# Turned copies of x1 and c1: even duos copied by POOL, odd duos by transfers into one tile each, and half stores

## The chip, the cores and the metric

The kernel runs on one core of one Trainium2 chip. The metric is the device time of one launch in microseconds (us), the median of the runs.

## The reference

Two convolution layers in float32 on 32 images of 16 channels, 256 by 256:

```python
# layer 0
y   = conv3x3(x, conv_w)                       # 16 -> 16 channels, no bias
h   = relu(einsum('bchw,kc->bkhw', y, w1) + b1)    # 16 -> 128
x1  = x + einsum('bkhw,ck->bchw', h, w2) + b2      # 128 -> 16
# layer 1
c1  = relu(conv3x3(x1, d1) + e1)
out = conv3x3(c1, d2) + e2 + x1
```

## The kernel before, in words

**Tiling.** The images are stacked into tall columns of rows (PER_STRIPE images per stripe, 258 rows each), four stripes side by side, two images beside each other in a row of COLS = 512 columns. A block is 8 rows of every stripe; there are BLOCKS = 129. A duo is two neighbouring rows of a stripe with their 16 channels, so 32 partitions (QUAD); four duos fill the 128 partitions of a tile and four slots (STRIPES) of 512 columns stand behind one another in it, so a tile [128, 4, 512] of float32 is one block. A 3x3 convolution of two output rows needs four input rows, that is two neighbouring duos, and a matmul reads 64 neighbouring partitions (HALF). Half the pairs of duos are neighbours in the tile as it is written (x1_sb, c1_sb); for the others the kernel keeps a second, "turned" copy (x1_turned, c1_turned), in which the even duos (partitions 0 to 31 and 96 to 127) are the same and the odd duos (partitions 32 to 95) are moved by two slots: slots 2 and 3 hold the block's own slots 0 and 1, and slots 0 and 1 hold slots 2 and 3 of the block before.

**Order of the work.** The order is written out by hand: `rounds` (L129) runs `step(n)` for n from 0 to BLOCKS + LAG - 1 on every engine, and the steps are unrolled. On PE (L316) a step has eight segments. Each begins with one convolution or update and ends with `hidden(n, i)` (L295), the eight matmuls from y to the hidden layer for one eighth of a block:

- segment 1: `update(n-2, 2)` and `update(n-2, 3)`, the matmuls from the hidden layer back to 16 channels
- segment 2: `conv0_(0)` of block n; segment 3: `conv2_(n-4, 1)`; segment 4: `conv0_(1)` of block n
- segment 5: `update(n-1, 0)` and `update(n-1, 1)`; segment 6: `conv1_(n-2, 0)`
- segment 7: `conv2_(n-3, 0)`; segment 8: `conv1_(n-2, 1)`

`hidden(n, 8)` is the first that works on block n, and waits for y_copied (L301); `hidden(n+1, 1)` to `hidden(n+1, 7)` do the rest of the block. The eight PSUM banks are four pairs that rotate by segment (`seg_pair`, L43); `emptied` (L264) lists which engine must have read a pair before PE writes into it.

**y.** y is split into a high and a low float32r part. For each half of a block ACT casts the bank into ya (`high`, L375), DVE subtracts to y_low (`low`, L425), ACT casts ya into yb (`high_b`, L379). Then SP issues the eight transfers of `copy_low` (L149), 16 partitions each, that put y_low beside the high part in ya and yb.

**x1 and c1.** DVE writes x1_sb (`add_update`, L430), a ring of three, from the update's banks and xr_sb, to which POOL has added the bias (L205, its only work in a step). ACT writes c1_sb (`relu_c1`, L384), two tiles. DVE writes out_sb in two halves (`add_x1`, L438).

**SP's queue.** SP issues every transfer of a step, in this order (`step`, L161): once x1 of block n-2 is ready the four transfers of `turn` (L155; L157 the two parts of the even duos, L158 the odd duos' slots 0 and 1, L159 the odd duos' slots 2 and 3, which go into the other turned tile for the next block), then the load of xr; after the first half of conv0 the load of x_sb[0] for block n+1; after the second half of out_sb the store (L147); after the second half of conv0 the load of x_sb[1]; after y_low and yb `copy_low`; after c1 of block n-2 the four transfers of its `turn`. Each of x1_turned and c1_turned has two tiles. PE waits for x1_copied before `conv1_(n-2, 0)` (L345) and for c1_copied before both halves of conv2 (L330, L350).

Of the kernel before, what the change touches and what calls it, by code (L numbers as in the profile page):

```python
# [7 lines left out]
SIDE = 2  # L8
COLS = SIDE * W
P = 128  # L10
# [37 lines left out]
def build_program(nc, xs, xr, conv0_w, conv1_w, conv2_w, mix1_w, mix2_w, mix1_b, x1_b, c1_b, out_b,  # L48
# [3 lines left out]
    with ExitStack() as ctx:  # L52
# [34 lines left out]
        x1_sb = [sbuf(f"x1_sb{i}", [P, STRIPES, COLS]) for i in range(X1_RING)]  # L87
        x1_turned = [sbuf(f"x1_turned{i}", [P, STRIPES, COLS]) for i in range(2)]
        c1_sb = [sbuf(f"c1_sb{i}", [P, STRIPES, COLS]) for i in range(2)]
        c1_turned = [sbuf(f"c1_turned{i}", [P, STRIPES, COLS]) for i in range(2)]  # L90
        out_sb = sbuf("out_sb", [P, STRIPES, COLS])
# [5 lines left out]
        xr_loaded = [sem(f"xr_loaded{i}") for i in range(2)]  # L97
        stored = sem("stored")
        cleared = sem("cleared")
# [11 lines left out]
        xb_ready = sem("xb_ready")  # L111
        x1_ready = sem("x1_ready")
        x1_copied = sem("x1_copied")
        conv1_done = sem("conv1_done")
        c1_ready = sem("c1_ready")
        c1_copied = sem("c1_copied")
        conv2_done = sem("conv2_done")
        out_ready = sem("out_ready")

        LOADS = 10  # L120
        Y_COPIES, TURN = 16 * 8, 16 * 4
        block = ctx.enter_context(nc.Block())
# [10 lines left out]
        odd_duos = slice(QUAD, 3 * QUAD)  # L133
        even_duos = (slice(0, QUAD), slice(3 * QUAD, P))

        @block.sync
        def _(sp):
            def load_x(n, q):
                sp.dma_start(x_sb[q][:].rearrange("p d w -> p (d w)"), xs[bass.ds((2 * n + q) * P, P), :]
                             ).then_inc(x_loaded[q], 16)  # L140

            def load_xr(n):
                sp.dma_start(xr_sb[n % 2][:].rearrange("p s w -> p (s w)"), xr[bass.ds(n * P, P), :]
                             ).then_inc(xr_loaded[n % 2], 16)

            def store(n):
                sp.dma_start(out[bass.ds(n * P, P), :], out_sb[:].rearrange("p s w -> p (s w)")).then_inc(stored, 16)  # L147

            def copy_low(n):  # L149
                for c in range(4):  # L150
                    first, second = slice(QUAD * c, QUAD * c + CH), slice(QUAD * c + CH, QUAD * (c + 1))
                    sp.dma_start(ya[n % 2][second].bitcast(f32), y_low[first].bitcast(f32)).then_inc(y_copied, 16)  # L152
                    sp.dma_start(yb[n % 2][first].bitcast(f32), y_low[second].bitcast(f32)).then_inc(y_copied, 16)  # L153

            def turn(here, to, after, done):  # L155
                for part in even_duos:
                    sp.dma_start(to[part], here[part]).then_inc(done, 16)  # L157
                sp.dma_start(to[odd_duos, 2:4, :], here[odd_duos, 0:2, :]).then_inc(done, 16)  # L158
                sp.dma_start(after[odd_duos, 0:2, :], here[odd_duos, 2:4, :]).then_inc(done, 16)  # L159

            def step(n):  # L161
                if exists(n - 2):
                    sp.wait_ge(x1_ready, 4 * (n - 2) + 4)
                    turn(x1_sb[(n - 2) % X1_RING], x1_turned[n % 2], x1_turned[(n + 1) % 2], x1_copied)
                    if exists(n):
                        load_xr(n)
                if exists(n + 1):
                    sp.wait_ge(conv0_done, 2 * n + 1)
                    load_x(n + 1, 0)
                if exists(n - 4):  # L170
                    sp.wait_ge(out_ready, 2 * (n - 4) + 2)
# [22 lines left out]
            sp.wait_ge(stored, 16 * BLOCKS)  # L194

        @block.gpsimd
        def _(pool):
            for tile in (*x1_turned, *c1_turned):
                nc.gpsimd.memset(tile[:], 0.0).then_inc(cleared, 1)

            def step(n):
                if exists(n):
                    pool.wait_ge(xr_loaded[n % 2], 16 * (n // 2) + 16)
                    for k in range(2):
                        nc.gpsimd.tensor_scalar(xr_sb[n % 2][:, k::2, :], xr_sb[n % 2][:, k::2, :],  # L205
                                                x1_bias_at[:, 2 * n + k:2 * n + k + 1], None, ALU.add
                                                ).then_inc(xb_ready, 1)

            pool.wait_ge(tables_ready, 2)
# [3 lines left out]
        def _(pe):  # L213
# [20 lines left out]
            def conv1_(n, k, pair):  # L234

                for step in range(3):
                    for q in range(2):
                        for d, tile in enumerate((x1_turned[n % 2], x1_sb[n % X1_RING])):
                            for u in range(2):
# [4 lines left out]
            def conv2_(n, k, pair):  # L244

                for step in range(3):
                    for u in range(2):
                        for d, (tile, at) in enumerate(((c1_sb[n % 2], k), (c1_turned[(n + k) % 2], 1 - k))):
                            for q in range(2):
# [14 lines left out]
            def emptied(n, i):  # L264
# [8 lines left out]
                if i == 3 and exists(n - 4):  # L273
                    pe.wait_ge(out_ready, 2 * (n - 4) + 2)
                if i == 4 and exists(n):
                    pe.wait_ge(y_hi, 2 * n + 2)
                    pe.wait_ge(y_lo, 2 * n + 2)
                if i == 5 and exists(n - 1):
                    pe.wait_ge(x1_ready, 4 * (n - 1) + 2)
# [36 lines left out]
            def step(n):  # L316
# [39 lines left out]
                if n == 0:  # L356
                    pe.wait_ge(weights_loaded, 16 * LOADS)
                    pe.wait_ge(mix1_split, 2)
                    pe.wait_ge(cleared, 4)
                hidden(n, 8)  # L360
# [5 lines left out]
        def _(act):  # L366
# [22 lines left out]
            def step(n):  # L389
# [4 lines left out]
                if exists(n):  # L394
                    high_b(n, 0)
                relu_hidden(n, 3)
                if exists(n):
                    high(n, 1, seg_pair(4))
                relu_hidden(n, 4)
                if exists(n):  # L400
                    high_b(n, 1)
                relu_hidden(n, 5)
# [13 lines left out]
        def _(dve):  # L416
# [29 lines left out]
            def step(n):  # L446
# [4 lines left out]
                if exists(n):  # L451
                    low(n, 0, seg_pair(2))
                relu_hidden(n, 2)
                if exists(n - 4):
                    add_x1(n - 4, 1, seg_pair(3))
                relu_hidden(n, 3)
                if exists(n):
                    low(n, 1, seg_pair(4))
                relu_hidden(n, 4)
# [106 lines left out]
```

## Time and profile before

| | us |
|---|---|
| median of 3 runs | 3998.91 |
| lowest, highest | 3985.33, 4013.44 |
| profiled execution, its own time | 3986.92 |
| its span | 3985.1 |

All views below are of that one profiled execution. PE is TensorE's matmuls, PEld its weight loads, DVE is VectorE, ACT ScalarE, POOL GpSimd, SP SyncE and SPq its issuing of transfers. L312 is line 312 of the kernel. A tile is named without its number and digits, so x_sb stands for x_sb and x1_sb, x_turned for x1_turned, c_turned for c1_turned. Busy time of PE is modelled at its ends. An entry such as "A <- B" in a table of waits is idle time of A that ended when B finished.

### The profile page before, as it was taken

What the parts mean: (1) busy time and instruction counts of PE and PEld (TensorE: products, weight loads), DVE (VectorE), ACT (ScalarE), POOL (GpSimd) and SP (SyncE); (2) the same over time, 40 slices, a digit from 0 to 9 for tenths busy, and PEclk for the clock granted to TensorE, in tenths of its full rate; (3) what the DMA queues carried; (4) which work ended last, traced back from release to release, by engine and by line L of the source; (5) the groups of instructions that cost most, each with busy time, mean ns of one, the idle gap of its engine ahead of it and who ended that gap; (6) DMA issues with size and microseconds to landing.
All of it is one profiled execution on the core that took longest, in us unless ns stands there. A gap on an engine that the chain in (4) does not pass through costs nothing.

```text
span 3985.1 us, 117066 instructions
## 1 busy us (share of the span) xinstructions
PE 3771.0 (95%) x53664; PEld 1178.9 (30%) x53664; DVE 2270.9 (57%) x2068; ACT 1899.2 (48%) x1807; POOL 737.9 (19%) x266
## 2 busy tenths in 40 slices
PE   6999999999999999999999999999999999999997
PEld 1323233323333232232322233322323233223332
DVE  3555555555565565555555555655555555555553
ACT  3444444444455454444444444444444444444542
POOL 2211121121121121112111211211112112111210
PEclk8999999999999999999999999999999999999998
DMA  6888887888888888888888888888878788888874
GB/s 189 250 235 236 241 258 232 246 251 244 240 257 246 241 261 238 236 241 253 239 239 240 249 238 244 254 239 239 241 235 253 232 242 248 243 234 248 260 240 137
DMA packets 175446, 955.13 MB, mean 240 GB/s; under 512 B 42224, under 2 KB 42864, under 8 KB 75888
## 3 DMA queue, kind: packets, MB, share of 16 engines
q1 hardware_dynamic: 174960, 947.64, 79.9%
q8 instruction: 428, 7.01, 0.8%
q14 instruction: 58, 0.48, 0.0%
HBM read 406.41 MB, written 135.27 MB: 136 GB/s over the span
## 4 chain that ended last, share of the span: by engine, by line
PE 52%; DMA 23%; SPq 14%; ACT 9%; issue 1%; DVE 0%
PE banks L220 30%; DMA yb<-y_low 21%; PE banks L259 13%; PE banks L312 9%; SPq L152 7%; SPq L153 6%; ACT ya L377 3%; ACT hid L372 3%; ACT yb L381 3%; DMA c_turned<-c_sb 2%; ACT c_sb L386 0%; SPq L157 0%; SPq L158 0%; DMA x_sb<-xs 0%; DVE y_low L427 0%
## 5 line engine op out<-in xcount | busy, mean ns | idle before, releaser
L372 ACT ACTIVATE hid<-banks,mix_bias 128x1024 f32<-128x1024 f32 x1032 | 1150.7, 1115 | 1166.3 <-PE banks L312 1165.9
L422 DVE TENSOR_SCALAR hid<-banks,mix_bias 128x1024 f32<-128x1024 f32 x1032 | 1318.0, 1277 | 638.7 <-PE banks L312 638.7
L220 PE MATMUL banks<-x_sb,conv 64*32 64x510 f32 (+1 forms) x18576 | 1446.4, 594 | 9.3 <-DMA x_sb<-xs 8.0
L205 POOL TENSOR_SCALAR xr_sb<-xr_sb,x_bias_at 128x1024 f32<-128x1024 f32 x258 | 730.7, 2844 | 3161.6 <-DMA xr_sb<-xr 3161.6
L259 PE MATMUL banks<-hid,mix 128*32 128x512 f32 x8256 | 959.7, 606 | 0.0
L220 PE MATMUL banks<-c_sb,conv 64*32 64x510 f32 (+1 forms) x6192 | 727.0, 598 | 25.1 <-DMA c_turned<-c_sb 21.1
L220 PE MATMUL banks<-c_turned,conv 64*32 64x510 f32 (+1 forms) x6192 | 726.9, 598 | 0.0
L220 PE MATMUL banks<-x_turned,conv 64*32 64x510 f32 (+1 forms) x6192 | 718.6, 592 | 0.0
L427 DVE TENSOR_TENSOR y_low<-banks,ya 128x1024 fp32r<-128x1024 f32 x258 | 316.0, 1225 | 588.1 <-ACT ya L377 588.1
L434 DVE SCALAR_TENSOR_TENSOR x_sb<-banks,x_keep,xr_sb 128x512 f32<-128x512 f32 x516 | 386.3, 749 | 234.9 <-PE banks L259 224.5
L220 PEld LDWEIGHTS banks<-x_sb,conv 64*32 64x32 f32 x18576 | 394.7, 106 | 391.9 <-issue 343.1
L386 ACT ACTIVATE c_sb<-banks,c_bias_at 128x1024 f32<-128x1024 f32 x258 | 287.4, 1114 | 446.5 <-PE banks L220 446.5
L442 DVE SCALAR_TENSOR_TENSOR out_sb<-banks,out_bias,x_sb 128x1024 f32<-128x1024 f32 x258 | 331.4, 1284 | 238.9 <-PE banks L220 230.9
L377 ACT CAST ya<-banks 128x1024 fp32r<-128x1024 f32 x258 | 261.2, 1013 | 432.7 <-PE banks L220 432.6
L312 PE MATMUL banks<-ya,mix_hi 32*128 32x512 f32 x2064 | 261.9, 497 | 164.5 <-DMA yb<-y_low 160.5
L259 PEld LDWEIGHTS banks<-hid,mix 128*32 128x32 f32 x8256 | 245.4, 111 | 576.1 <-issue 542.2
L220 PEld LDWEIGHTS banks<-c_sb,conv 64*32 64x32 f32 x6192 | 191.2, 107 | 410.3 <-issue 410.3
L220 PEld LDWEIGHTS banks<-x_turned,conv 64*32 64x32 f32 x6192 | 188.2, 106 | 379.4 <-issue 379.4
L312 PEld LDWEIGHTS banks<-ya,mix_hi 32*128 32x128 f32 x2064 | 99.0, 182 | 602.4 <-issue 343.1
L312 PE MATMUL banks<-yb,mix_hi 32*128 32x512 f32 x2064 | 261.1, 496 | 9.5 <-DVE y_low L427 5.4
L381 ACT CAST yb<-ya 128x1024 fp32r<-128x1024 f32 x258 | 269.8, 1046 | 0.1
L312 PEld LDWEIGHTS banks<-yb,mix_hi 32*128 32x128 f32 x2064 | 98.8, 181 | 439.5 <-issue 435.9
(16 smaller groups left out, 816.7 us busy)
## 6 DMA issues: line engine op xcount, KB each, us to landing
x_sb<-xs SPq DMA_DIRECT2D x258, 1024.0 KB, 11.2
xr_sb<-xr SPq DMA_DIRECT2D x129, 1024.0 KB, 7.8
x_turned<-x_sb SPq DMA_DIRECT2D x516, 256.0 KB, 4.0
c_turned<-c_sb SPq DMA_DIRECT2D x516, 256.0 KB, 4.0
out<-out_sb SPq DMA_DIRECT2D x129, 1024.0 KB, 9.3
ya<-y_low SPq DMA_DIRECT2D x516, 128.0 KB, 6.7
yb<-y_low SPq DMA_DIRECT2D x516, 128.0 KB, 7.1
conv<-conv_w SPq DMA_DIRECT2D x2, 96.0 KB, 3.1
```

What stands on the lines that cost most here:

```text
L205: nc.gpsimd.tensor_scalar(xr_sb[n % 2][:, k::2, :], xr_sb[n % 2][:, k::2, :], x1_bias_at[:, 2 * n + k:2 * n + k + 1], None, ALU.add).then_ ...
L220: return nc.tensor.matmul(to[:, :, w], weights[rows, tap, :], src[:, :, r], start=(step == 0), stop=(step == 2))
L259: last = nc.tensor.matmul(bank(pair, j % 2, c), mix2[:, row, :], hid[(8 * n + 2 * j + row) % HID_RING][:, c, :], start=(row == 0), stop=(r ...
L312: last = nc.tensor.matmul(banks[:, 2 * ((pair + 1 + c // 2) % 4) + c % 2, :], weights[rows, :], tile[rows, j, :], start=(weights is mix1_h ...
L372: nc.scalar.activation(hid[m % HID_RING][:, 0:2, :], banks[:, 2 * pair:2 * pair + 2, :], ACT.Relu, bias=mix1_bias[:, 0:1]).then_inc(relu_a ...
L377: nc.scalar.copy(ya[n % 2][:, 2 * q:2 * q + 2, :], banks[:, 2 * pair:2 * pair + 2, :]).then_inc(y_hi, 1)
L381: nc.scalar.copy(yb[n % 2][:, 2 * q:2 * q + 2, :], ya[n % 2][:, 2 * q:2 * q + 2, :].bitcast(f32)).then_inc(y_hi_b, 1)
L386: nc.scalar.activation(c1_sb[n % 2][:, 2 * k:2 * k + 2, :], banks[:, 2 * pair:2 * pair + 2, :], ACT.Relu, bias=c1_bias_at[:, bass.ds(2 * n ...
L422: nc.vector.tensor_scalar(hid[m % HID_RING][:, 2:4, :], banks[:, 2 * pair:2 * pair + 2, :], mix1_bias[:, 0:1], 0.0, ALU.add, ALU.max).then ...
L427: nc.vector.tensor_tensor(y_low[:, 2 * q:2 * q + 2, :], banks[:, 2 * pair:2 * pair + 2, :], ya[n % 2][:, 2 * q:2 * q + 2, :].bitcast(f32), ...
L434: nc.vector.scalar_tensor_tensor(x1_sb[n % X1_RING][:, 2 * k + q, :], banks[:, 2 * pair + k, :], x1_keep[:, bass.ds(2 * n + k, 1)], xr_sb[ ...
L442: nc.vector.scalar_tensor_tensor(out_sb[:, 2 * k:2 * k + 2, :], banks[:, 2 * pair:2 * pair + 2, :], out_bias[:, 0:1], x1_sb[n % X1_RING][: ...
```

## The change

- **Turned tiles.** x1_turned and c1_turned are one tile each in place of two. POOL copies the whole of x1_sb (block n-2) into x1_turned with one `tensor_copy` at the start of step n, and the whole of c1_sb (block n-2) into c1_turned at the end of the step, and counts x1_even and c1_even. SP then issues two transfers over the odd duos (`turn_odd`): slots 2 and 3 of the block before go to slots 0 and 1, the block's own slots 0 and 1 go to slots 2 and 3. TURN falls from 16 * 4 to 16 * 2.
- **PE's order.** The second half of conv0 moves from segment 4 to segment 3, and `conv2_(n-4, 1)` from segment 3 to segment 4; ACT's `high(n, 1)`, `high_b(n, 1)`, DVE's `low(n, 1)` and `add_x1(n-4, 1)` move with them, and so do the waits in `emptied`.
- **Stores.** The output is laid out by halves of a block and stored in two transfers of half the size, each with a semaphore of its own.
- **SP's order.** Load of xr, x1's odd duos, `copy_low`, store of the second half of block n-4, both loads of x for block n+1, store of the first half of block n-3, c1's odd duos.
- **Rest.** POOL clears out_sb alone in place of four turned tiles, since it serves as the zeros before block 0. DVE waits for out_ready before it writes x1_sb over block n-3.

```diff
-        x1_turned = [sbuf(f"x1_turned{i}", [P, STRIPES, COLS]) for i in range(2)]
+        x1_turned = sbuf("x1_turned", [P, STRIPES, COLS])
-        c1_turned = [sbuf(f"c1_turned{i}", [P, STRIPES, COLS]) for i in range(2)]
+        c1_turned = sbuf("c1_turned", [P, STRIPES, COLS])
...
-        stored = sem("stored")
+        stored = [sem(f"stored{k}") for k in range(2)]
...
-        Y_COPIES, TURN = 16 * 8, 16 * 4
+        Y_COPIES, TURN = 16 * 8, 16 * 2
...
-            def turn(here, to, after, done):
-                for part in even_duos:
-                    sp.dma_start(to[part], here[part]).then_inc(done, 16)
+            def turn_odd(before, here, to, done):
+                sp.dma_start(to[odd_duos, 0:2, :], before[odd_duos, 2:4, :]).then_inc(done, 16)
                 sp.dma_start(to[odd_duos, 2:4, :], here[odd_duos, 0:2, :]).then_inc(done, 16)
-                sp.dma_start(after[odd_duos, 0:2, :], here[odd_duos, 2:4, :]).then_inc(done, 16)
 
             def step(n):
                 if exists(n - 2):
-                    sp.wait_ge(x1_ready, 4 * (n - 2) + 4)
-                    turn(x1_sb[(n - 2) % X1_RING], x1_turned[n % 2], x1_turned[(n + 1) % 2], x1_copied)
                     if exists(n):
+                        sp.wait_ge(x1_ready, 4 * (n - 2) + 4)
                         load_xr(n)
-                if exists(n + 1):
-                    sp.wait_ge(conv0_done, 2 * n + 1)
-                    load_x(n + 1, 0)
-                if exists(n - 4):
-                    sp.wait_ge(out_ready, 2 * (n - 4) + 2)
-                    store(n - 4)
-                if exists(n):
-                    if exists(n + 1):
-                        sp.wait_ge(conv0_done, 2 * n + 2)
-                        load_x(n + 1, 1)
+                    sp.wait_ge(x1_even, n - 1)
+                    turn_odd(zero if n == 2 else x1_sb[(n - 3) % X1_RING], x1_sb[(n - 2) % X1_RING], x1_turned, x1_copied)
+                if exists(n):
                     sp.wait_ge(y_lo, 2 * n + 2)
                     sp.wait_ge(y_hi_b, 2 * n + 2)
                     copy_low(n)
-                if exists(n - 2):
-                    sp.wait_ge(c1_ready, 2 * (n - 2) + 2)
-                    turn(c1_sb[n % 2], c1_turned[n % 2], c1_turned[(n + 1) % 2], c1_copied)
+                if exists(n - 4):
+                    sp.wait_ge(out_ready, 2 * (n - 4) + 2)
+                    store(n - 4, 1)
+                if exists(n + 1):
+                    sp.wait_ge(conv0_done, 2 * n + 2)
+                    for q in range(2):
+                        load_x(n + 1, q)
+                if exists(n - 3):
+                    sp.wait_ge(out_ready, 2 * (n - 3) + 1)
+                    store(n - 3, 0)
+                if exists(n - 2):
+                    sp.wait_ge(c1_even, n - 1)
+                    turn_odd(zero if n == 2 else c1_sb[(n + 1) % 2], c1_sb[n % 2], c1_turned, c1_copied)
...
         @block.gpsimd
         def _(pool):
-            for tile in (*x1_turned, *c1_turned):
-                nc.gpsimd.memset(tile[:], 0.0).then_inc(cleared, 1)
+            nc.gpsimd.memset(zero[:], 0.0).then_inc(cleared, 1)
 
             def step(n):
+                if exists(n - 2):
+                    pool.wait_ge(x1_ready, 4 * (n - 2) + 4)
+                    nc.gpsimd.tensor_copy(x1_turned[:], x1_sb[(n - 2) % X1_RING][:]).then_inc(x1_even, 1)
                 if exists(n):
                     pool.wait_ge(xr_loaded[n % 2], 16 * (n // 2) + 16)
                     for k in range(2):
                         nc.gpsimd.tensor_scalar(xr_sb[n % 2][:, k::2, :], xr_sb[n % 2][:, k::2, :],
                                                 x1_bias_at[:, 2 * n + k:2 * n + k + 1], None, ALU.add
                                                 ).then_inc(xb_ready, 1)
+                if exists(n - 2):
+                    pool.wait_ge(c1_ready, 2 * (n - 2) + 2)
+                    nc.gpsimd.tensor_copy(c1_turned[:], c1_sb[n % 2][:]).then_inc(c1_even, 1)
...
+                if exists(n):
+                    before_segment(n, 3)
+                    pe.wait_ge(x_loaded[1], 16 * n + 16)
+                    conv0_(1, seg_pair(3))
+                hidden(n, 3)
                 if exists(n - 4):
-                    before_segment(n, 3)
+                    before_segment(n, 4)
                     if exists(n - 3):
                         pe.wait_ge(c1_copied, TURN * (n - 2))
-                    conv2_(n - 4, 1, seg_pair(3))
-                hidden(n, 3)
-                if exists(n):
-                    before_segment(n, 4)
-                    pe.wait_ge(x_loaded[1], 16 * n + 16)
-                    conv0_(1, seg_pair(4))
+                    conv2_(n - 4, 1, seg_pair(4))
                 hidden(n, 4)
...
             def add_update(n, j, pair):
+                if j == 0 and exists(n - X1_RING):
+                    dve.wait_ge(out_ready, 2 * (n - X1_RING) + 2)
...
             def add_x1(n, k, pair):
-                if k == 0 and exists(n - 1):
-                    dve.wait_ge(stored, 16 * n)
+                if exists(n - 1):
+                    dve.wait_ge(stored[k], 16 * n)
```

## Rows read from the trace of the kernel before

**Rows 1.** The page's busy times, and one stretch of 1000 us (PEclk: granted clock)

```profile
PE 3771.0 (95%) x53664; PEld 1178.9 (30%) x53664; DVE 2270.9 (57%) x2068; ACT 1899.2 (48%) x1807; POOL 737.9 (19%) x266
...
core 0: us, PE busy (x) PEld busy (x) DVE busy (x) ACT busy (x) POOL busy (x), PEclk, DMA share, GB/s
145.00:1145.00 1000.00, 960.46 (x13744) 300.43 (x13728) 580.48 (x528) 485.31 (x462) 186.93 (x66) 0.99 0.82 244
```

**Rows 2.** Who waited for whom: us in total, times, longest us

```profile
PE banks L312 <- DMA yb<-y_low: 160.5, 119, 13.5
...
PE banks L220 <- DMA c_turned<-c_sb: 21.1, 11, 7.3
...
DVE out_sb L442 <- DMA out<-out_sb: 8.0, 2, 4.0
```

**Rows 3.** The chain that ended last, from 2000 to 2031: start us, us, what

```profile
2000.10 2.73 PE banks L220 x48
2002.83 0.67 PE banks L312 x6
2003.50 2.81 PE banks L220 x48
...
2006.34 1.01 ACT ya L377
...
2009.37 0.54 SPq L152
...
2013.77 9.03 DMA yb<-y_low
...
2022.85 0.73 PE banks L312 x6
2023.58 3.57 PE banks L259 x32
```

**Rows 4.** The chain's first and last hidden(n, 8) that waited for nothing, blocks 3 and 128

```profile
116.74 0.66 PE banks L312 x5
...
3904.15 0.68 PE banks L312 x8
```

**Rows 5.** SP's issues in order of time: start us, us, line, what

```profile
2006.33 0.33 SPq L139 DMA_DIRECT2D x_sb<-xs  x1
...
2023.10 0.69 SPq L158 DMA_DIRECT2D c_turned<-c_sb  x1
...
2028.00 1.17 SPq L157 DMA_DIRECT2D x_turned<-x_sb  x2
```

**Rows 6.** From issue to landing, by line or tile: L139, c_turned, L153, in this order

```profile
DMA to landing us min/median/max: 4.8/11.2/14.7
...
DMA to landing us min/median/max: 3.2/4.0/6.9
...
DMA to landing us min/median/max: 3.6/7.1/9.5
```

**Rows 7.** Groups by form, POOL: busy us, mean ns of one

```profile
L205 POOL TENSOR_SCALAR xr_sb<-xr_sb,x_bias_at 128x1024 f32<-128x1024 f32 x258 | 730.7, 2844 | 3161.6 <-DMA xr_sb<-xr 3161.6
...
L199 POOL MEMSET c_turned<- 128x2048 f32 x2 | 3.6, 1805 | 0.0
```

**Rows 8.** DVE's y_low: duration ns min/median/max, over all 258

```profile
L427 DVE TENSOR_TENSOR y_low<-banks,ya x258: 1223/1225/1227, 14.5 to 3894.3; 128x1024 fp32r<-128x1024 f32 x129
```

**Rows 9.** The chain's last 60 us: start us, us, what

```profile
3934.88 1.12 ACT c_sb L386
...
3937.98 4.54 DMA c_turned<-c_sb
...
3968.24 1.49 issue
...
3972.54 2.47 issue
```

More of the change, by code:

```diff
@@ L112, in build_program @@
         x1_ready = sem("x1_ready")
+        x1_even = sem("x1_even")
         x1_copied = sem("x1_copied")
@@ L115, in build_program @@
         c1_ready = sem("c1_ready")
+        c1_even = sem("c1_even")
         c1_copied = sem("c1_copied")
@@ L133, in build_program @@
         odd_duos = slice(QUAD, 3 * QUAD)
-        even_duos = (slice(0, QUAD), slice(3 * QUAD, P))
+        zero = out_sb
         @block.sync
@@ L144, in load_xr, with store @@
                              ).then_inc(xr_loaded[n % 2], 16)
-            def store(n):
-                sp.dma_start(out[bass.ds(n * P, P), :], out_sb[:].rearrange("p s w -> p (s w)")).then_inc(stored, 16)
+            def store(n, k):
+                sp.dma_start(out[bass.ds((2 * n + k) * P, P), :],
+                             out_sb[:, 2 * k:2 * k + 2, :].rearrange("p s w -> p (s w)")).then_inc(stored[k], 16)
             def copy_low(n):
@@ L193, in _ @@
             rounds(step)
-            sp.wait_ge(stored, 16 * BLOCKS)
+            for k in range(2):
+                sp.wait_ge(stored[k], 16 * BLOCKS)
         @block.gpsimd
         def _(pool):
-            for tile in (*x1_turned, *c1_turned):
-                nc.gpsimd.memset(tile[:], 0.0).then_inc(cleared, 1)
+            nc.gpsimd.memset(zero[:], 0.0).then_inc(cleared, 1)
             def step(n):
+                if exists(n - 2):
+                    pool.wait_ge(x1_ready, 4 * (n - 2) + 4)
+                    nc.gpsimd.tensor_copy(x1_turned[:], x1_sb[(n - 2) % X1_RING][:]).then_inc(x1_even, 1)
                 if exists(n):
@@ L237, in conv1_ @@
                     for q in range(2):
-                        for d, tile in enumerate((x1_turned[n % 2], x1_sb[n % X1_RING])):
+                        for d, tile in enumerate((x1_turned, x1_sb[n % X1_RING])):
                             for u in range(2):
@@ L247, in conv2_ @@
                     for u in range(2):
-                        for d, (tile, at) in enumerate(((c1_sb[n % 2], k), (c1_turned[(n + k) % 2], 1 - k))):
+                        for d, (tile, at) in enumerate(((c1_sb[n % 2], k), (c1_turned, 1 - k))):
                             for q in range(2):
@@ L272, in emptied @@
                     pe.wait_ge(y_lo, 2 * n + 1)
-                if i == 3 and exists(n - 4):
-                    pe.wait_ge(out_ready, 2 * (n - 4) + 2)
-                if i == 4 and exists(n):
+                if i == 3 and exists(n):
                     pe.wait_ge(y_hi, 2 * n + 2)
                     pe.wait_ge(y_lo, 2 * n + 2)
+                if i == 4 and exists(n - 4):
+                    pe.wait_ge(out_ready, 2 * (n - 4) + 2)
                 if i == 5 and exists(n - 1):
@@ L358, in step @@
                     pe.wait_ge(mix1_split, 2)
-                    pe.wait_ge(cleared, 4)
+                    pe.wait_ge(cleared, 1)
                 hidden(n, 8)
@@ L395, in step @@
                     high_b(n, 0)
+                if exists(n):
+                    high(n, 1, seg_pair(3))
                 relu_hidden(n, 3)
                 if exists(n):
-                    high(n, 1, seg_pair(4))
+                    high_b(n, 1)
                 relu_hidden(n, 4)
-                if exists(n):
-                    high_b(n, 1)
                 relu_hidden(n, 5)
@@ L453, in step @@
                 relu_hidden(n, 2)
+                if exists(n):
+                    low(n, 1, seg_pair(3))
+                relu_hidden(n, 3)
                 if exists(n - 4):
[L455 to L458, printed above, removed]
+                    add_x1(n - 4, 1, seg_pair(4))
                 relu_hidden(n, 4)
@@ L558 @@
         args[name] = nc.dram_tensor(name, a.shape, mybir.dt.from_np(a.dtype), kind="ExternalInput").ap()
-    out = nc.dram_tensor("out", (BLOCKS * P, STRIPES * COLS), mybir.dt.float32, kind="ExternalOutput").ap()
+    out = nc.dram_tensor("out", (2 * BLOCKS * P, 2 * COLS), mybir.dt.float32, kind="ExternalOutput").ap()
     build_program(nc, out=out, **args)
     r = run_bass_kernel_spmd(nc, [arrays], core_ids=[0])
-    got = np.asarray(r.results[0]["out"]).reshape(BLOCKS, 2, 2, 2, CH, 2, 2, SIDE, W)
-    got = np.stack((got[:, 0], got[:, 1, ::-1]), 1)
-    got = got.transpose(6, 1, 0, 5, 2, 3, 7, 4, 8).reshape(STRIPES * PER_STRIPE, PITCH, SIDE, CH, W)[:, :H]
+    got = np.asarray(r.results[0]["out"]).reshape(BLOCKS, 2, 2, 2, 2, CH, 2, SIDE, W)
+    got = np.stack((got[:, :, 0], got[:, :, 1, ::-1]), 2)
+    got = got.transpose(6, 2, 0, 1, 3, 4, 7, 5, 8).reshape(STRIPES * PER_STRIPE, PITCH, SIDE, CH, W)[:, :H]
     return np.ascontiguousarray(got.transpose(0, 2, 3, 1, 4)).reshape(IMAGES, CH, H, W)
```

## The prediction

> **What bounds the kernel now.** I read the busy times first. PE is busy for 95% of the span, and in 1000 us of the middle for 960 us at a granted clock of 0.99, the upper of its two levels; DVE has 57%, ACT 48%, POOL 19%, and the transfers keep their engines busy for 82% of that stretch [rows 1]. So the end is set by PE, plus whatever makes PE wait. The table of waits names that: 160.5 us in 119 waits of `hidden` for the transfers of y_low, almost one in each of the 129 steps, 21.1 us for turned c1, and nothing else above 8 us [rows 2].
>
> The chain shows how such a wait comes about [rows 3]. The second half of conv0 ends at 2006.31. ACT's two casts with a relu between them take until SP issues the first copy at 2009.37, 3.0 us later. The eighth copy begins to issue at 2013.77, so seven issues took 4.4 us. It lands 9.03 us after that, at 2022.80, and the next `hidden` (that of segment 8) begins at 2022.85. All the transfers share one queue, and SP had issued a load of 1 MB at 2006.33, 3 us ahead of the copies [rows 5]. A copy takes between 3.6 and 9.5 us from its issue to landing, median 7.1 [rows 6]: that spread, with the same bytes each time, I read as the queue ahead of it.
>
> The price of a step follows. A convolution is 2.73 us (2.81 for one whose successor waits), a pair of updates 3.57, a `hidden` 0.67 [rows 3]. Without waits a step is 5 x 2.73 + 2.81 + 2 x 3.57 + 7 x 0.67 + 0.73 = 29.0 us. From `hidden(3, 8)` at 116.74 to `hidden(128, 8)` at 3904.15 there are 125 steps in 3787.4 us, 30.3 each [rows 4]. The difference, 1.27 us by 125 = 159 us, is the wait in rows 2 again. PE's busy share agrees: 0.960 x 30.3 = 29.1.
>
> **The change part by part.** I set t = 0 where segment 1 begins and lay out a step without waits, from rows 3: conv0's halves end at 7.0 and 10.4 (the second is now in segment 3), `conv2_(n-4, 1)` runs from 11.05, the second updates from 14.45, `conv1_(n-2, 0)` from 18.7, the last conv1 ends at 28.25, `hidden(n, 8)` runs from there to 28.95.
>
> *y, earlier by one segment.* The copies can be issued 3.0 us after the second half of conv0, now at 10.4 + 3.0 = 13.4. ACT has one more cast in this segment: `high_b` of the first half, `high`, a relu, `high_b`. I add 0.2. The eighth issue begins at 13.6 + 4.4 = 18.0. PE wants them at 28.25. So 10.2 us are there for a landing whose largest value so far is 9.5 [rows 6]. In front of the copies there are now one load of xr and 0.5 MB of odd duos, in place of four transfers of 1 MB and the turn. The wait should go: -159 us.
>
> *Bytes.* Even duos leave the queue: 2 x 0.5 MB of some 7 MB in a step, so the 82% of rows 1 fall to about 82 x 6/7 x 30.3/29.0 = 73%. That costs and gives nothing by itself.
>
> *POOL's copies.* No row shows a copy on POOL. From below it can't be shorter than the write alone, 1.80 us for 128x2048; from above it shouldn't be longer than two tensor_scalars that together read and write as much with arithmetic, 2 x 2.84 = 5.69 [rows 7]. I take the middle, 3.75, since it reads (the memset doesn't) and computes nothing. POOL's step is then 2 x 3.75 + 5.69 = 13.2 of 29 us, at the upper end 17.1.
> The Trainium skill (GPSIMD Engine Reference, 3.1, Elementwise) gives 1.8 cycles per element at 1.2 GHz as the best of a simple loop: an estimate by it is 2048 x 1.8 / 1.2 = 3.07 us, and the drain below would be 2 us shorter. It doesn't fit the 2844 ns of the tensor_scalar (3.3 cycles), so I don't rest on it.
>
> *c1's chain, the new tight one.* conv1 ends at 28.25, ACT's relu takes 1.12 [rows 9], POOL C, a handover 0.15, the first transfer's issue 0.7, and the second lands 4.0 to 4.6 us after its own issue [rows 5, 6, 9]. With C = 3.75 that is 28.25 + 1.15 + 3.75 + 0.15 + 0.74 + 4.5 = 38.5, in the next step's time 9.6; `conv2_(n-4, 1)` now begins at 11.05. It has 1.5 us to spare, thanks to the move to segment 4. The threshold is C = 5.2; with 5.69 a step becomes 29.5.
>
> *x1's chain.* The updates end at 3.57, x1 is ready 0.85 later (2028.00 against 2023.58 + 3.57) [rows 3, 5]. POOL has finished c1 by 0.5 + 3.75 = 4.3, so it copies from 4.4 to 8.2; the transfers land at 8.2 + 0.15 + 0.74 + 4.5 = 13.6, against 18.7. With C = 5.69 POOL is held by c1 until 6.2, and it is 17.3: still in time. What stands behind this new wait on SP is `copy_low` (may go at 13.6; SP is free from 9.9 or 13.8), the stores and loads. Its cost is hidden by `conv0` and `conv2`.
>
> *Loads of x.* The load of x_sb[0] used to go out after segment 2, at 7.0; now it stands behind copy_low and a store, at about 19.2, and both loads go one after the other. PE wants x_sb[0] at 28.95 + 4.24 = 33.2: 14.0 us, against landings of 4.8 to 14.7, median 11.2 [rows 6]. Those had up to 3 MB ahead of them, these have half a store. I cost it at nothing. This is the step that is least covered: at 14.7 every time the step would be 29.7.
>
> *Half stores.* In the drain DVE waited twice for a whole store, 8.0 us [rows 2], of which 1.49 + 2.47 show in the chain [rows 9]. With a semaphore for each half that goes: -4.
>
> *Drain.* There nothing covers c1's chain, three times. Before, from c1 ready (3936.00) to landing (3942.52) it took 6.5 us [rows 9]; now 3.75 + 0.15 + 0.74 + 4.5 = 9.1. That is +2.6 each, +8.
>
> *Start.* The first wait for y, 13.5 us [rows 2], is filling and stays, but the copies now precede the loads of x: -2. The other edits (one memset for four, DVE's wait for out_ready, which its own instruction one segment earlier has answered) cost nothing beside transfers and matmuls.
>
> Sum: -159 - 4 + 8 - 2 = -157, so 3986.9 becomes 3830 for the profiled execution. That execution lies at the low end of the runs (3985.3 to 4013.4, median 3998.9), so I add 5 for a median: 3835.
>
> **The rivals.**
> 1. *POOL's copy costs as the tensor_scalar does* (5.69). Then c1's chain sets the step: 17.2 (11.05 to 28.25) + 1.15 + 5.69 + 0.15 + 0.74 + 4.6 = 29.5, a gain of 0.8 in place of 1.27: 100 us, the drain +13: 3987 - 100 - 4 + 13 = about 3896. For it: the only elementwise work of POOL in the trace is that slow. Against: a copy has no scalar operand.
> 2. *The y wait goes and an equal one comes*, no change, about 3987 to 4000. It takes C + landing of c1's turn at 11.2 in place of 8.25, for example 5.69 with 5.5 (rows 6 show up to 6.9).
> 3. *The loads of x come too late*, the side of slower. Place: `conv0_(0)`, segment 2. A landing of L makes the step 19.2 + L - 4.24 = 14.96 + L. From L = 15.4 the kernel is slower than before; at 16.5 the step is 31.5, 1.2 x 125 = +150, about 4137. For it: 12 us later at issue. Against: fewer bytes in the queue, and no landing above 14.7 even with the load of before.
> The Trainium skill (DMA: Bandwidth & Descriptors, Anatomy of one DMA) has 2.0 us plus the bytes at 436 GB/s, which for half a store and one load is an estimate of 5.6 us: by that the load would never be late. The trace's median of twice that shows the queue, which the formula leaves out.
> 4. *DVE is held while POOL copies.* x1's copy (4.4 to 8.2) would push the relu of segment 1 to 9.4, and segment 3's convolution, which wants it at 7.65, waits 1.8: a step of 30.8, +0.5 x 125, about 4050. Against: y_low takes 1223 to 1227 ns in all 258 instances, many beside POOL's tensor_scalars [rows 8], so POOL's reading and writing hasn't held it.
> By the Trainium skill (SBUF — State Buffer, Who interferes with whom) a DVE instruction with at most one SBUF input outside the two-port modes doesn't contend with GpSimd; the trace agrees with its 4 ns of spread.
>
> **How the numbers follow.** Forecast 0.78; rival 1 0.09; rival 2 0.06; rival 3 0.04; rival 4 0.03. The first two are faster by over 1% (0.87), the third within 1% (0.06), the last two slower (0.07); 1% is about what a measurement of this kernel can tell. The low end is all of PE's waits in rows 2 gone (160.5 + 21.1 + 8): 3797, so 3800. The high end takes in rival 1 and the loads of x landing at 14.7 (0.7 x 125 = 88 on 3835), with the spread of runs: 3935.
>
> **What would show it.** PE's row for y_low falls from 160.5 to below 20 us, in the first steps alone; the step is 29.0; PE 98 to 99% busy; POOL near 45%; a copy on POOL between 1.8 and 5.7 us; DMA share near 73%; c_turned in the table of waits under 30 us, in the drain. Wrong would be a PE row for x_sb<-xs, x_turned or c_turned near 1 us by 119, or DVE's durations that vary.

## The result, and the profile after

The changed kernel takes 3788.13 us (median of 4 runs, 3787.03 to 3791.36) against 4005.07 us for the kernel before on the same chip (3985.33 to 4013.44). The ratio is 0.947, 95% interval 0.943 to 0.950. The direction was right and the size was not: I had forecast 3835 with a range of 3800 to 3935, and the time lies 12 us below the range. The profiled execution took 3789.2 us with a span of 3787.4, against 3986.9 and 3985.1.

The busy times and one stretch of the middle of the kernel after, the counterpart of [rows 1] (PEclk is the granted clock):

```profile
PE 3738.7 (99%) x53664; PEld 1173.5 (31%) x53664; DVE 2282.3 (60%) x2068; ACT 1888.8 (50%) x1807; POOL 1221.5 (32%) x521
...
core 0: us, PE busy (x) PEld busy (x) DVE busy (x) ACT busy (x) POOL busy (x), PEclk, DMA share, GB/s
145.00:1145.00 1000.00, 1000.00 (x14416) 313.75 (x14408) 612.96 (x555) 506.56 (x485) 329.01 (x139) 1.00 0.71 219
```

PE is busy in 1000 of 1000 us, where it had been in 960. The transfers' share fell from 0.82 to 0.71. The table of waits, all of PE's rows above 6 us (counterpart of [rows 2]):

```profile
PE banks L323 <- DMA yb<-y_low: 11.9, 1, 11.9
PE banks L231 <- DMA c_turned<-c_sb: 9.0, 2, 6.3
PE banks L231 <- DMA x_sb<-xs: 7.9, 2, 6.4
```

What is left is one wait for y and two for x while the pipeline fills, and two for turned c1 in the drain. In the middle the chain now runs through PE alone (counterpart of [rows 3]); both ends of one step are `hidden(n, 8)`:

```profile
2018.72 0.68 PE banks L323 x7
2019.39 3.57 PE banks L270 x32
...
2023.63 2.73 PE banks L231 x48
...
2047.60 0.68 PE banks L323 x7
2048.27 3.57 PE banks L270 x32
```

A step is 2047.60 - 2018.72 = 28.88 us. POOL's groups by form (counterpart of [rows 7]), and from issue to landing for c_turned, the y copies of L156 and the loads of x, in this order (counterpart of [rows 6]):

```profile
L213 POOL TENSOR_SCALAR xr_sb<-xr_sb,x_bias_at 128x1024 f32<-128x1024 f32 x258 | 731.1, 2847 | 458.7 <-DMA xr_sb<-xr 458.7
...
L209 POOL COPY x_turned<-x_sb 128x2048 f32<-128x2048 f32 x129 | 244.5, 1895 | 283.6 <-DVE x_sb L447 283.6
L218 POOL COPY c_turned<-c_sb 128x2048 f32<-128x2048 f32 x129 | 243.9, 1890 | 1806.0 <-ACT c_sb L397 1806.0
```

```profile
DMA to landing us min/median/max: 2.3/2.4/4.5
...
DMA to landing us min/median/max: 3.3/4.2/5.5
...
DMA to landing us min/median/max: 5.1/8.8/11.3
```

The copy takes 1.89 us, the memset's time plus 5%, and a third of the tensor_scalar's for the same bytes. The transfers of c1's turn land in 2.4 us in place of 4.0 (those of x1's in 3.9, nearly as before), the y copies in 4.2 in place of 7.1.

**Where the time went.** I cut each trace in three: up to `hidden(3, 8)`, from there to `hidden(128, 8)` (125 steps), and the rest. To do so I counted the `hidden` groups on PE's timeline, and this showed a slip in my rows: 3904.15 in [rows 4] is `hidden(128, 7)`; `hidden(128, 8)` of the kernel before begins at 3907.5, so its step is 30.33 and not 30.30 us.

| | start | 125 steps | a step | drain |
|---|---|---|---|---|
| before | 116.7 | 3790.8 | 30.33 | 77.6 |
| after | 112.6 | 3610.0 | 28.88 | 64.8 |
| gained | 4.1 | 180.8 | 1.45 | 12.8 |

PE's idle time between those two points explains only part of the 180.8 us. One window of each trace, before and then after:

```profile
116.74:3907.64 3790.90, 3639.84 (x52004) 1138.66 (x52008) 2198.76 (x2000) 1838.61 (x1750) 708.08 (x250) 0.99 0.82 243
```

```profile
112.66:3722.64 3609.98, 3609.98 (x52005) 1132.82 (x52004) 2209.82 (x2000) 1828.28 (x1750) 1181.73 (x500) 1.00 0.71 219
```

Before, PE was idle for 3790.9 - 3639.8 = 151 us (142.4 for y_low, 8.6 for c_turned), and its busy time was 29.9 us longer for the same instructions. Most of that is the clock. The chain of the kernel before around one longer wait, and two windows behind it:

```profile
2167.03 8.39 DMA yb<-y_low
2175.41 0.04 issue
2175.46 0.74 PE banks L312 x6
2176.20 5.22 PE banks L259 x32
2181.42 0.67 PE banks L312 x6
```

```profile
2172.00:2174.00 2.00, 1.13 (x24) 0.15 (x8) 0.32 (x1) 0.76 (x1) 0.00 (x0) 1.00 0.15 37
...
2176.00:2178.00 2.00, 2.00 (x16) 0.56 (x16) 1.28 (x1) 1.11 (x1) 0.00 (x0) 0.52 0.97 219
```

PE ran out of work in the window from 2172, got its copies at 2175.4, and then ran the first update at a granted clock of 0.52, the lower level (1.2 GHz): 5.22 us in place of 3.57. The chain of the middle has 12 updates of 4.8 to 5.3 us and one convolution of 4.5, together 21.1 us over their usual length. Another 8.4 us are the first `hidden` behind each of 112 waits for y in the chain, 0.74 in place of 0.67. 151 + 21 + 8 = 180 of the 181.

### The profile page after: what moved, and what is told of

It is laid out like the page before. It is cut to its first block, busy times and chain, and to the rows that moved or that the text cites. A ratio compares the mean times of both kernels' runs of the same rounds, so it can differ in the third digit from the quotient of the medians.

```text
span 3787.4 us, 117061 instructions
## 1 busy us (share of the span) xinstructions
PE 3738.7 (99%) x53664; PEld 1173.5 (31%) x53664; DVE 2282.3 (60%) x2068; ACT 1888.8 (50%) x1807; POOL 1221.5 (32%) x521
## 4 chain that ended last, share of the span: by engine, by line
PE 98%; issue 1%; DMA 0%; DVE 0%; SPq 0%; ACT 0%; POOLq 0%; POOL 0%
PE banks L231 56%; PE banks L270 24%; PE banks L323 18%; DMA x_sb<-xs 0%; DVE y_low L438 0%; DMA yb<-y_low 0%; ACT hid L383 0%; SPq L192 0%; ACT ya L388 0%; SPq L155 0%; DVE hid L433 0%; DMA c_turned<-c_sb 0%; POOLq L52 0%; SPq L156 0%; POOL x_turned L209 0%
## 5 line engine op out<-in xcount | busy, mean ns | idle before, releaser
L433 DVE TENSOR_SCALAR hid<-banks,mix_bias 128x1024 f32<-128x1024 f32 x1032 | 1317.9, 1277 | 482.4 <-PE banks L323 482.3
L270 PE MATMUL banks<-hid,mix 128*32 128x512 f32 x8256 | 942.5, 597 | 0.8 <-DVE hid L433 0.8
L218 POOL COPY c_turned<-c_sb 128x2048 f32<-128x2048 f32 x129 | 243.9, 1890 | 1806.0 <-ACT c_sb L397 1806.0
L438 DVE TENSOR_TENSOR y_low<-banks,ya 128x1024 fp32r<-128x1024 f32 x258 | 315.9, 1225 | 457.9 <-ACT ya L388 457.9
L209 POOL COPY x_turned<-x_sb 128x2048 f32<-128x2048 f32 x129 | 244.5, 1895 | 283.6 <-DVE x_sb L447 283.6
```

Of the source, the lines that this page charges most:

```text
L270: last = nc.tensor.matmul(bank(pair, j % 2, c), mix2[:, row, :], hid[(8 * n + 2 * j + row) % HID_RING][:, c, :], start=(row == 0), stop=(r ...
L433: nc.vector.tensor_scalar(hid[m % HID_RING][:, 2:4, :], banks[:, 2 * pair:2 * pair + 2, :], mix1_bias[:, 0:1], 0.0, ALU.add, ALU.max).then ...
L438: nc.vector.tensor_tensor(y_low[:, 2 * q:2 * q + 2, :], banks[:, 2 * pair:2 * pair + 2, :], ya[n % 2][:, 2 * q:2 * q + 2, :].bitcast(f32), ...
```

## The experiments

Every time is the median of 4 runs, every ratio is to the kernel before on the same chip. A step and the drain are from the profiled execution, cut as above. A time "of a step" counts from the start of segment 1, as in the prediction, and is the median over those 125 steps.

**Theories.** A: the copies of y are issued one segment earlier, and this frees them. B: what counts is what lies ahead of them in the queue. C: it is the bytes that POOL takes off the queue.

### The segments alone, with the store behind the y copies (e1)

```diff
 # kernel before, PE, ACT and DVE: second half of conv0 in segment 3, conv2_(n-4, 1) in segment 4
+                if j == 0 and exists(n - X1_RING):
+                    dve.wait_ge(out_ready, 2 * (n - X1_RING) + 2)
 # SP: load_x(n+1, 0), load_x(n+1, 1), copy_low(n), then
-                    store(n - 4)     (was ahead of load_x(n+1, 1))
+                    store(n - 4)
```

> The kernel before with only the second half of conv0 in segment 3 and conv2 in segment 4. The loads of x stay ahead of the y copies in the queue, even duos go by transfers, stores are whole. Theory A (the copies are issued one segment, 3.4 us, earlier, and that is what frees y): the wait for y_low falls from 142 us between hidden(3, 8) and hidden(128, 8) to under 10, time near 3815 us. Theory B (what counts is what lies ahead of the copies in the queue): they land later after their issue than before, 50 to 100 us of the wait stay, time 3880 to 3930. Theory C (POOL's copies, that is fewer bytes, free y): nearly all of the wait stays, time above 3950.

Measured: 4279.9 us, ratio 1.072 (1.067 to 1.078), a step of 32.6. No theory had that. The y wait did go, as A says (13.6 us in one wait), but another came. From its table of waits:

```profile
DVE out_sb L444 <- DMA out<-out_sb: 721.9, 127, 8.3
...
PE banks L312 <- issue: 289.5, 126, 4.9
```

and its chain:

```profile
2025.79 9.31 DMA out<-out_sb
2035.10 0.03 issue
...
2035.19 1.28 DVE out_sb L444
2036.47 1.20 DVE hid L422
2037.68 0.04 issue
2037.72 5.34 PE banks L259 x32
```

The whole store is issued behind the y copies and lands 9.3 us later, at 2035.1. DVE has to wait for it before it writes the first half of the next out_sb (segment 7), its relu is queued behind that, and PE waits for the relu, again with an update at the lower clock (5.34 us). By the trace the store goes out 20.7 us into a step and lands at 30.0; in the changed kernel DVE writes the first half of out_sb at 25.0. So the experiment had moved a second thing.

### SP's order alone (e2)

```diff
 # kernel before, SP
-load_x(n+1, 0); store(n-4); load_x(n+1, 1); copy_low(n)
+copy_low(n); store(n-4); load_x(n+1, 0); load_x(n+1, 1)
```

> The kernel before with only SP's order changed: the store, then the y copies, then both loads of x. Segments, turned tiles and stores as before. Theory B: the copies land some 4 to 5 us after issue in place of 7.1, the last at about 26 us of a step against 28.25, so the y wait goes, time near 3810 to 3830. Theory A: the copies are issued no earlier, most of the wait stays, time above 3930. My fear of rival 3: both loads of x go out 3.4 us later than in the changed kernel, 11.4 us before PE wants the first; with landings of 8.8 to 11.3 PE may wait for x_sb now and then, up to 30 us in total.

Measured: 4454.6 us, ratio 1.116 (1.111 to 1.121), a step of 34.0. The copies landed in 4.2 us, as B says, and it cost more than it gave: DVE waited 731 us for the store as in e1, and PE 115 us for turned c1, whose transfers now stood behind the late loads of x (7.3 us to landing in place of 4.0). The store itself lands fast here, in 6.4 us, but goes out at 24.5 us of a step and lands at 31.0. The expectation names another order than the edit has: the store ahead of the copies. That order was not run on the kernel before, so theory B by itself, with nothing put in the store's way, stays untested.

### POOL's copies alone (e3)

```diff
 # kernel before: single turned tiles, POOL's two copies, turn_odd; SP's order otherwise kept
-turn(...); load_xr(n)
+load_xr(n); turn_odd(...)      (once x1_even)
```

> The kernel before with only the turned tiles changed: one tile each, POOL copies it whole, two transfers for the odd duos. Segments, the order of the y copies and loads, and whole stores as before. Theory C: the y wait goes, time below 3830. Theories A and B: 1 MB of 7 is gone from a step's queue, some 1.7 us of landing at the rate before, so the wait shrinks from 1.14 to about 0.3 to 0.6 us a step: time 3850 to 3920.

Measured: 3832.4 us, ratio 0.959 (0.956 to 0.963), a step of 29.10, drain 72.0. That is 85% of the middle's gain (154 of 181 us) from this part alone, and the time lies between what C and what A and B had forecast. Its row for y:

```profile
PE banks L318 <- DMA yb<-y_low: 35.0, 33, 12.7
```

Between the two marks PE's wait for y is down to 18.9 us. The rate of the queue accounts for that: the eighth copy lands at 27.9 us of a step (median) in place of 29.5, 1.6 us earlier, about the 1.7 that I had put on 1 MB. Before, the 116 waits between the marks had a mean of 1.2 us and a longest of 3.0; 1.6 us off each of them leaves 18. Where I went wrong was the step from landing to wait: most of the waits were shorter than what was taken off. The copies on POOL also bring c1's turn forward: it lands at 5.6 us of a step, and `conv2_(n-4, 1)`, still in segment 3, wants it at 7.65. There is no wait for turned c1 in the middle.

### The changed kernel with the even duos by transfers (e4)

```diff
+                for part in (slice(0, QUAD), slice(3 * QUAD, P)):
+                    sp.dma_start(to[part], here[part]).then_inc(done, 16)
-                    nc.gpsimd.tensor_copy(x1_turned[:], ...)   and the one for c1_turned
```

> The changed kernel with the even duos by transfers again (single tiles, two more transfers for each turn, no copy on POOL). Theory C: the y wait comes back, time above 3900. Theories A and B: it stays away, PE's steps stay 28.9 us, time 3790 to 3800; the last c1 chains then end with four transfers' issue and landing (about 6.5 us) in place of copy and two (4.9), which costs the drain 3 to 5 us.

Measured: 3855.8 us, ratio 0.965 (0.961 to 0.969), a step of 29.36. The y wait stayed away, so C is not needed for it. But the transfers take 89% of the queue's time and another wait shows: x_turned<-x_sb, 42.9 us in 42 waits. The time was 60 us above my expectation. The edit leaves the load of xr where the changed kernel has it, now 0.4 us ahead of the four transfers of x1's turn and not behind them as in the kernel before; the last of them lands at 18.3 us of a step, against 11.2 there, and PE wants it at 18.7. So this wait need not be the price of the even duos alone, and no run puts the load behind the turn.

### The changed kernel with the old segments (e5)

```diff
-segment 3: conv0_(1), segment 4: conv2_(n-4, 1)
+segment 3: conv2_(n-4, 1), segment 4: conv0_(1)
```

> The changed kernel with the segments of before (conv2 in segment 3, the second half of conv0 in segment 4); POOL's copies, half stores and SP's order stay. If the earlier segment matters beside the rest, the y copies issued 3.4 us later than in the changed kernel make PE wait again, 30 us or more. If not, they still land at about 21.3 + 5.5 = 26.8 us of the step at the latest, against 28.25, and no wait for y comes; the loads of x go out at 22.6, 10.5 us before PE wants the first, against landings up to 11.3, so a few waits for x_sb: 3788 to 3805.

Measured: 3894.5 us, ratio 0.973 (0.970 to 0.975), a step of 29.70. Neither case (the better had 3788 to 3805): PE hardly waits for y, nor for x_sb, but for turned c1:

```profile
PE banks L231 <- DMA c_turned<-c_sb: 94.3, 96, 6.3
```

The chain shows the loop that I had worked out for C, with a longer landing:

```profile
2016.87 1.12 ACT c_sb L397
2017.99 0.05 issue
2018.04 1.90 POOL c_turned L218
...
2020.54 4.79 DMA c_turned<-c_sb
...
2025.46 2.80 PE banks L231 x48
```

So the move of `conv2_(n-4, 1)` to segment 4 is what lets c1's turn be late. The y copies gain from the same move, but with the new order of SP it is c1 that needs it: the loads of x go out after the copies and are still in the queue when the turn comes, which here lands in 4.3 us (median), against 2.4 in the changed kernel.

### The changed kernel with whole stores (e7)

> The changed kernel with whole stores: one transfer of 1 MB after the y copies, one semaphore. Theory S (new, from e1 and e2: a whole store issued behind the y copies lands after DVE wants to write the first half of out_sb in segment 7, and PE waits behind DVE for its bank): the store goes out at 18.7 and lands 6 to 9 us later, DVE wants it at 24.8: 0 to 3 us of a step, a row of DVE waiting for the store of over 100 us, time 3850 to 4100. Rival: half stores matter in the drain alone, time 3790 to 3800.

Measured: 3796.6 us, ratio 0.948 (0.946 to 0.950), a step of 28.89, drain 69.7. DVE does wait, 301 us in 127 waits, 2.4 in a step, but its slack covers it and PE doesn't wait. Theory S holds for DVE and not for the time. Half stores give 8 us here, 5 of them in the drain. What sets e1 and e2 apart is when the store lands: here it goes out at 18.9 us of a step and lands at 25.7, 0.7 us behind the moment at which DVE could write, in e1 it lands at 30.0 (out at 20.7, 9.4 us to landing behind both loads of x) and in e2 at 31.0 (out at 24.5).

### The segments alone, with the store ahead (e9)

```diff
 # e1, SP
-copy_low(n); store(n-4)
+store(n-4); copy_low(n)
```

> e1 with one thing changed: the whole store goes out before the y copies (waiting for out_sb's second half from segment 4) and not behind them. Nothing on POOL, four transfers a turn. Theory: e1 was slow since its store went out 6 us later and DVE waited for its landing in segment 7, not since the segments moved. Then DVE's wait for the store falls from 722 us to under 150, the y copies (issued from about 15.4) land by 25 to 27 us of the step against 28.25, and the time is 3790 to 3850. If the move of the segments itself hurts, it stays above 4000.

Measured: 3814.1 us, ratio 0.953 (0.950 to 0.956), a step of 29.02, drain 70.9. One line moved in SP's order against e1 gives 466 us. DVE's wait for the store, and PE's for y:

```profile
DVE out_sb L442 <- DMA out<-out_sb: 38.5, 16, 4.6
...
PE banks L310 <- DMA yb<-y_low: 27.8, 26, 13.6
```

With no copies on POOL, four transfers a turn and whole stores, the move of the segments alone has 164 of the middle's 181 us. It is close: the eighth copy lands at 28.0 us of a step (median), and PE wants it at 28.25. The edit moves two things, conv0 earlier and `conv2_(n-4, 1)` later, and no run has one of them alone.

### Half stores alone (e8)

> The kernel before with half stores alone: 0.5 MB in place of 1 MB ahead of the y copies, the other half after segment 7, ahead of c1's turn. Theory (the y copies land when what is ahead of them has drained): 0.5 MB is 1.7 us at the queue's rate, so the wait of 1.14 us a step falls to about 0.4, c1's turn lands a little later: 3860 to 3920. Rival (half stores matter in the drain alone): 3985 to 3995.

Measured: 3894.2 us, ratio 0.973 (0.970 to 0.976), a step of 29.60. The y wait fell to 33.9 us in all, but turned c1 rose to 71.6 us in 42 waits. The half store that now goes out ahead of its turn need not be the reason: the last transfer of the turn lands at 7.3 us of a step, and at 7.4 in the run without transfers of y_low, which has the whole store, and `conv2_(n-4, 1)` in segment 3 wants it at 7.65.

### The changed kernel with the loads of x first (e6)

> The changed kernel with both loads of x ahead of the y copies in SP's queue, each as soon as its half of conv0 is done; segments, POOL's copies and half stores stay. If SP's order matters beside the rest, PE waits for y again, time above 3810. If the segment and the lighter queue are enough: the copies land by 23 to 25 us of the step against 28.25, c1's turn finds an empty queue, steps stay 28.88, the start is 2 us longer: 3786 to 3795.

Measured: 3795.0 us, ratio 0.948 (0.945 to 0.951), a step of 28.92, start 114.2 in place of 112.6. SP's new order is worth some 7 us beside the rest, a fifth of them at the start.

### No transfers of y_low at all

The kernel before without `copy_low`; `hidden(n, 8)` waits for yb and y_low. The low part of y is left out of the product.

> The kernel before without the eight transfers of y_low (the low parts are left out of the product; hidden(n, 8) waits for yb and y_low instead). It shows what the wait for y cost in all. If the price is the idle time in the table of waits (142 us between hidden(3, 8) and hidden(128, 8)): about 3830. If the wait costs the lower clock behind it and the refill of the pipeline too (30 us more, as the two traces say): a step is 28.88, about 3790 to 3800.

Measured: 3887.9 us, ratio 0.971 (0.969 to 0.973), a step of 29.62. I had expected 3790 to 3830. Taking away everything that the y wait was about, transfers and wait, gives only 0.7 us of a step, 89 us in the middle: PE then waits for turned c1, a row that had 21.1 us before [rows 2].

```profile
PE banks L219 <- DMA c_turned<-c_sb: 88.6, 49, 7.3
```

The last transfer of c1's turn lands at 7.4 us of a step (median) against the 7.65 at which segment 3 wants it, so it is late whenever it takes a little longer. Before, PE stood waiting for y just ahead of it, and that hid it. So y is worth half of the change by itself; for the rest c1's turn has to be in time as well.

### POOL's copy three and four times

```diff
+                for _ in range(2):      (3 for four times)
+                    nc.gpsimd.tensor_copy(to[:], here[:]).then_inc(again, 1)
+                    pool.wait_ge(again, ...)
```

> The changed kernel with each copy on POOL made three times, 5.7 us and two handovers in place of 1.9. My prediction's rival 1 (landing 4.6 us after issue): a step of 29.5, about 3870. With the landing measured after the change (2.4 us for c_turned, 3.9 for x_turned): c1 lands at 9.6 of the next step against 11.05, x1 at 17.0 against 18.7, so no wait in the middle and only the drain longer by 3 times 4 us: 3795 to 3805.

Measured: 3809.3 us, ratio 0.951 (0.949 to 0.954), a step of 28.92, drain 78.0. My rival 1 had priced a copy of 5.7 us at 3896; it costs 21, of which 13 are the drain; the later expectation (3795 to 3805) was 4 us too low.

> The changed kernel with each copy on POOL made four times (7.7 us). With the landings of the x3 run (2.4 and 2.5 us): c1's chain from conv2's start to conv2's start is 17.2 + 1.3 + 7.7 + 0.1 + 0.6 + 2.4 = 29.3, x1's 9.55 + 1.3 + 15.4 + 0.1 + 0.55 + 2.5 = 29.4, so a step of about 29.4 in place of 28.88: +65 us in the middle and +20 in the drain, about 3870. It is the far side of the threshold that the x3 run should be below.

Measured: 3929.6 us, ratio 0.981 (0.977 to 0.985). The chain of its middle:

```profile
2015.58 1.12 ACT c_sb L408
...
2022.62 1.91 POOL c_turned L229
...
2025.12 2.37 DMA c_turned<-c_sb
...
2027.62 2.80 PE banks L242 x48
...
2045.04 1.12 ACT c_sb L408
```

From relu to relu it is 2045.04 - 2015.58 = 29.46, where the sum had 29.3 to 29.4. The mean step is 29.85, and the time 60 us above the 3870 that the sum gave: x1's chain adds waits (25.1 us), and the granted clock over the run is 0.989 in place of 0.995. The threshold lies between 5.7 and 7.7 us.

## Why the prediction was right or wrong

- **The bound (right).** PE and its wait for y_low bounded the kernel, and the wait went. That a wait costs more than its idle time I missed, as the next two points say.
- **The y wait, -159 (too small).** This is the term of the sum that was mis-sized first. I took a step without waits as 29.0 and got 1.27 us a step; measured are 28.88 and 30.33, 1.45 a step, 181 us. Two slips make it. I read two pieces of the chain that border on a wait, 2.81 and 0.73, as PE's work, while without waits every convolution is 2.73 and every `hidden` 0.67: 6 x 2.73 + 2 x 3.57 + 8 x 0.67 = 28.88. That is 0.15 by 125 = 19 us. And my last mark was `hidden(128, 7)`: 3.4 us. My remark that PE's busy share agreed was no check, since the stretched updates count as busy.
- **The low end of the range (wrong).** I bounded the gain by PE's idle rows, 190 us. The clock behind the longer waits (21 us) and the first `hidden` behind each wait (8 us) stood outside them, and so did part of what the drain gained. (Of the 190 us 29 are still there, at the start and in the drain.) The profiled execution gained 197.7 us in place of the 157 of the sum: 22 more from the step, 17 from the drain, 2 from the start.
- **Drain, +8 - 4 (wrong sign).** It became 12.8 us shorter. Of c1's chain I had the copy at 3.75 and the landing at 4.5; it is 1.89 and 2.4, so 4.9 us from c1 ready to landed in place of 9.1, less than the 6.5 of before. By the runs, POOL's copies alone shorten the drain by 5.6, the segments alone by 6.7, and half stores are worth 4.9 of the changed kernel's but 1.4 alone; the parts overlap. Some of it is the clock: PE is busy for 48.8 us of the drain in place of 52.7, with the same 696 matmuls, at a mean granted clock of 0.92 in place of 0.85.
- **POOL's copy (mis-sized).** The middle of two bounds was the wrong choice; the lower, the memset, was nearly right. The Trainium skill (GPSIMD Engine Reference, 3.1, Elementwise) gave an estimate of 3.07 us by its 1.8 cycles per element; the trace has 1.89, so that was also too long. The same section gives 1.03 cycles for loop bodies that are bound by their ports, an estimate of 1.76 us, which is much nearer.
- **Start, -2.** Measured -4.
- **c1's chain as the new tight one (right in place, not in slack).** Its deadline of 11.05 and the loop were right (with the fourfold copy the loop came out within 0.2 us of the sum), the landing was not: 5.7 us still fits.
- **Which part does it.** The prediction gave the whole -159 to the earlier segment and the lighter queue together, and didn't ask what each does alone. The runs say: the segments alone 164 us of the middle, POOL's copies alone 154, and all together 181. They overlap: each removes most of the wait for y and also puts c1's turn in time, the segments since `conv2_(n-4, 1)` wants it 3.4 us later, POOL's copies since it lands 1.8 us earlier. Half stores alone give 91, and no transfers of y_low 89: those two help y alone, and then c1's turn waits.
- **Rival 3, loads of x too late.** It didn't come: landings of 8.8 (median) and 11.3 (longest) against 14.0. The fit that I held beside it (the Trainium skill, DMA: Bandwidth & Descriptors, Anatomy of one DMA), with its 5.6 us, is given there for transfers that GpSimd issues, and these are SP's. **Rival 4, DVE held by POOL.** It didn't come: the y_low instruction still takes 1225 ns and the relu 1277, the same means as before. The rivals that I didn't have are those that the runs brought: a whole store behind the copies (e1, e2), and c1's turn behind late loads of x (e2, e5).

## What to carry to other kernels

Price a wait by the step with it less the step without it, not by its idle row: the granted clock and the pipeline behind it cost more, and the work of a step is read from pieces of the chain that border on no wait. In a queue that all transfers share, moving one ahead moves the others back: look for who waits for each (here the store by DVE, the turn by PE) and not only for the one that is late. When one wait sets the end, take it away altogether once and see which comes next; here it was 0.7 us of 1.45 behind.

## What the runs showed of the hardware

- PE at the lower clock (1.2 GHz) behind longer waits: a granted clock of 0.52 in the 2 us behind a wait that ended at 2175.4, and an update of 5.22 us in place of 3.57. In the middle of the kernel before this happened 13 times (12 updates, one convolution), in that of the changed one not once. The waits just before were 1.9 to 3.0 us long; 15 others of that length had no such fall behind them.
- On POOL a float32 copy of 128x2048 takes 1.89 us, while the tensor_scalar takes 2.84 us for half the elements: three times as much per element. I had not expected the operation to matter that much.
- Two transfers of the same 256 KB land differently. The odd duos' (64 partitions) take 2.35 us (median) from issue to landing when they are the first of c1's turn in the changed kernel; the even duos' (32 partitions) take 3.3 when they are the first of it in the run without transfers of y_low, where the transfers' engines had stood all but still for 8 us (a DMA share of at most 0.03 from 2026 to 2034). Why the form costs 1 us no run shows.
- What goes ahead counts too. The two transfers of x1's turn land in 3.9 us (median) in the changed kernel, where the load of xr is issued 2.0 us ahead of them, and in 2.5 with the threefold copy, where it is 4.5 us ahead.
- In a turn of four the last transfer takes 1.1 us to issue and 4.0 to land, in a turn of two 0.59 and 2.4 (c1). How much of this is the form of the others and how much their number is open.
